# The value products of eight attention tiles: one block on TensorE instead of two

**Trace summary.** How to read it: one execution, slowest core, us unless ns; L and a number is a source line. 1 busy time by engine, 2 the same in 40 slices (tenths; PEclk the granted TensorE clock), 3 DMA queues, 4 the chain that set the end, 5 groups by cost and what they waited for, 6 DMA issues and landing times. The chain is left out here.

```text
span 1281.6 us, 27336 instructions
## 1 busy us (share of the span) xinstructions
PE 1099.9 (86%) x8034; PEld 756.4 (59%) x8042; DVE 1066.4 (83%) x3525; ACT 746.5 (58%) x1513; POOL 296.2 (23%) x756
## 2 busy tenths in 40 slices
PE   2788888894999995487777779999999999999997
PEld 1566666673986663344444346666666666666665
DVE  5688888884886765688888879999999999999996
ACT  1444444350335552222223279999999989999996
POOL 0333344342200001523320032222222222222211
PEclk9899999996899997678888889999999999999999
DMA  6311111120102226223211201111111111111110
GB/s 187 95 54 54 59 58 56 45 75 17 42 27 81 77 82 215 92 81 95 58 52 34 66 19 38 39 44 38 44 39 44 37 45 38 44 38 47 38 47 10
DMA packets 79123, 75.29 MB, mean 59 GB/s; under 512 B 10585, under 2 KB 71538, under 8 KB 78978
## 3 DMA queue, kind: packets, MB, share of 16 engines
q1 hardware_dynamic: 74482, 64.10, 16.0%
q0 software_dynamic: 4496, 9.45, 2.4%
HBM read 42.52 MB, written 31.00 MB: 57 GB/s over the span
## 5 line engine op out<-in xcount | busy, mean ns | idle before, releaser
L1766 ACT ACTIVATE pr<-sm,nmx 128x512 f32<-128x512 f32 x512 | 355.7, 720 | 38.8 <-POOL nmx L1828 32.5
L1779 DVE CUSTOM_DVE_ANT_0 sm<-bank,mask 128x512 f32<-128x512 f32 x512 | 340.7, 684 | 35.6 <-PE bank L1716 25.0
L1735 PE MATMUL bank<-ident,pr 128*128 128x128 f32 x2048 | 319.8, 279 | 12.4 <-ACT pr L1766 7.2
L1735 PEld LDWEIGHTS bank<-ident,pr 128*128 128x128 f32 x2048 | 236.1, 141 | 121.8 <-issue 85.0
L1828 POOL TENSOR_SCALAR nmx<-mx 128x1 f32<-128x1 f32 x512 | 106.3, 208 | 409.6 <-DVE mx L1779 348.0
L1716 PE MATMUL bank<-kx,qx 72*128 72x512 bf16 x512 | 196.4, 384 | 3.1 <-PEq L1238 3.0
L1787 DVE COPY y_all<-bank 128x512 f32<-128x512 f32 x256 | 175.5, 686 | 1.4 <-PE bank L1735 1.4
L1748 ACT COPY y_all<-bank 128x512 f32<-128x512 f32 x256 | 146.1, 571 | 6.9 <-PE bank L1735 6.3
L1678 PE MATMUL bank<-y_all,vpad 128*32 128x256 f32 x2048 | 136.8, 385 | 0.9 <-DVE y_all L1787 0.9
L1345 PE MATMUL bank<-ew,x2T 128*128 128x512 f32 x128 | 81.1, 781 | 23.6 <-DVEq L1544 23.6
L1678 PEld LDWEIGHTS bank<-y_all,vpad 128*32 128x32 f32 x2048 | 53.8, 109 | 63.1 <-issue 40.1
(11 more groups left out here) (282 smaller groups left out, 1777.3 us busy)
## 6 DMA issues: line engine op xcount, KB each, us to landing
qx<-q_d SPq DMA_DIRECT2D x128, 72.0 KB
kx<-k_d SPq DMA_DIRECT2D x128, 72.0 KB
mask<-mirror_d SPq DMA_DIRECT2D x16, 448.0 KB, 9.0
q_d<-parts SPq DMA_DIRECT2D x40, 128.0 KB, 2.4
xr<-xs_d SPq DMA_DIRECT2D x72, 64.0 KB, 1.8
ys_d<-yo SPq DMA_DIRECT2D x72, 64.0 KB, 1.7
xT_d<-xT SPq DMA_DIRECT2D x8, 512.0 KB, 2.6
dec_d<-dec_bc SPq DMA_DIRECT2D x8, 512.0 KB, 2.6
```

Of the source, the lines that this page charges most:

```text
L1735: i = pe.transpose(bank_of(k)[:, kt * P:(kt + 1) * P], pr[:, k % 4, kt * P:(kt + 1) * P], ident[:])
L1766: nc.scalar.activation(pr[:, n % 4], sm[:, n % 4], ACT.Exp, bias=nmx[:, n % 4:n % 4 + 1]).then_inc(D["pr_ok"], 1)
L1779: nc.vector.tensor_tensor_reduce(sm[:, n % 4], banks[n % 3], mask[:, h, first:first + S], 1.0, -3e38, ALU.mult, ALU.max, mx[:, n % 4:n % 4 ...
```

**Timings so far.**

| what | value |
|---|---|
| time, median of 3 runs | 1284.46 us (1283.59 to 1284.87) |
| profiled execution: its own time / its span | 1284.65 us / 1281.6 us |
| busy in the span: TensorE matmul | 1099.9 us (86%) |
| busy: VectorE | 1066.4 us (83%) |
| busy: ScalarE | 746.5 us (58%) |
| busy from 1000 to 1100 us: TensorE, VectorE, ScalarE | 98.48, 93.27, 91.29 us |
| granted TensorE clock from 1000 to 1100 us | 1.00 |

**Computes.**

```python
attn_scores = einsum('bhqd,bhkd->bhqk', q, k) / sqrt(D)
attn_scores = attn_scores * decay_mask[None]
attn_probs = softmax(attn_scores, axis=-1)
out = einsum('bhqk,bhkd->bhqd', attn_probs, v)
out = out.transpose(0, 2, 1, 3).reshape(B, S, H * D)
return einsum('bse,fe->bsf', out, Wo) + bo
```

**Patch.** The second part of the value products moves from step 17 to step 13 of its group, where it follows the first part directly. Nothing else is edited.

```diff
             BACK = 3
             GROUPS = LAST // 8
-            PV_AT = (13, 17)
+            PV_AT = (13, 13)
             SUM_AT = (44, 64 + 12)
```

**After the run.** New time over old: 1.0366, so slower.

The kernel with one block takes 1331.37 us (median of 4 runs, 1330.58 to 1331.72) against 1284.19 us before (1283.59 to 1284.87): 47.2 us more, ratio 1.0366 with a 95% interval from 1.0348 to 1.0384. The profiled execution has a span of 1329.9 us.

What follows compares the result with a forecast made beforehand. It took the attention stage's chain of waits to lie on TensorE, with VectorE almost as loaded and starving at the block. A central 0.52 us per group times 63 adds 33 us, giving 1317 us, range 1294 to 1340.

Steps and rivals of the forecast that it cites:

- TensorE saves a switch of about 0.15 us per group: Attention stage, TensorE: two value blocks in a row save one switch, 10 us over 64 groups if TensorE alone set pace.
- The scores behind the block come 0.85 to 1.0 us later: TensorE behind the joined block, lengthened to about 1.9 to 2.0 us: the next scores come 0.85 to 1.0 us later.
- VectorE has about four operations, 2.4 us, when the block begins, and the change adds none: VectorE at block start: about four operations left, 2.4 us, just covering a 1.0 us block with transposes and scores behind it.
- Only three score banks exist, so TensorE cannot run further ahead: Score banks between TensorE and VectorE: only three exist, so TensorE cannot run further ahead; no separate size given.
- A group becomes 0.4 to 0.7 us longer, central 0.52 us, hence 33 us: Attention stage: each group grows by 0.4 to 0.7 us, central 0.52; times 63 that is 33 us.
- 1.1 to 1.4 us at one block less 0.6 us at two: VectorE's idling per group: 1.1 to 1.4 us at the one block instead of about 0.6 us at two.
- starvation at the block: VectorE at the value block runs out of scores and idles 1.1 to 1.4 us.
- VectorE cannot catch up afterwards because it works at its own pace: VectorE behind the block: an operation every 0.61 us, 7.3 us of about 7.9 us per group, so lost time stays.
- The way to the other side: Score banks full enough that VectorE hardly starves; 0.15 us saved in each of 64 groups gives 1275 us; faster 0.13.

**Why the prediction was right in direction, and where it was off.**

The main cause of the measured loss of 47.2 us: while TensorE runs through all 32 value instructions of a group of eight attention tiles in one block, it makes no scores, and VectorE, which multiplies the scores by the mask, runs dry. VectorE starts an operation every 0.61 us; at the one block its next product comes 2.10 us behind the last operation, 1.49 us late, where it lost 0.18 us and 0.44 us, 0.62 us in all, at two shorter blocks. A group takes 8.97 us instead of 8.19 us. Moving both parts together to the other step left the time at 1333.2 us, so it is the packing and not the place.

- *TensorE saves a switch of about 0.15 us per group.* It saved more, 0.29 us: one block of 1.86 us against two of 1.00 us, and one set of transposes fewer at 0.59 us instead of 0.44 us. The Trainium skill, "TensorEngine Tiling (Array Packing)", section Key Properties, states that changing the tiling mode drains TensorE. The trace agrees: its weight loads stood idle 40.1 us ahead of 126 value blocks before and 21.2 us ahead of 64 after, 0.32 and 0.33 us at each. Nothing of it reached the end, since TensorE then waited 58.6 us ahead of its transposes instead of 12.4 us.
- *The scores behind the block come 0.85 to 1.0 us later.* Right: from the last scores ahead of the block to the first behind it, 1.81 us before and 2.66 us after, 0.85 us more.
- *VectorE has about four operations, 2.4 us, when the block begins, and the change adds none.* This step failed: the change took from this store. With the operation that is running there were four before and three after, and the work left when the block began lasted 1.92 us before (1005.06 us to one step behind 1006.37 us) and 1.46 us after (1006.74 us to one step behind 1007.59 us). The transposes ahead of the block waited for an exponential that ScalarE, held up by a late maximum behind the block before, reached late, and the scores behind those transposes came 0.46 us later against VectorE's own course. Late supply and long block add up: 0.85 + 0.46 = 1.31 us of further delay at this block, from 0.18 us before (a product 0.79 us behind the last, where 0.61 us is the step) to 1.49 us by the same measure, of which the profile's brackets show 1.42 us.
- *Only three score banks exist, so TensorE cannot run further ahead.* The banks, the accumulator memory that the scores go into, were not what held it. Before and after alike, the scores waited just once in the whole run, for 1.0 us, for the maximum that frees their bank. They were late because of their place in TensorE's fixed order, behind the value block and behind waiting transposes.
- *A group becomes 0.4 to 0.7 us longer, central 0.52 us, hence 33 us.* This term was too small: 0.78 us per group, and 63 x 0.78 = 49 us for the stage. Part of that is the smaller store. Part is the sum itself: 1.1 to 1.4 us at one block less 0.6 us at two makes 0.5 to 0.8 us, and no reason was given for the lower figure. The forecast of 1317 us fell short by 14 us; that the time lay inside 1294 to 1340 us owes something to the width of that range. The direction and starvation at the block as the mechanism held.
- *VectorE cannot catch up afterwards because it works at its own pace.* The trace of the changed kernel bears this out: behind the idle time VectorE's operations follow each other every 0.61 us until the next block, and twelve of them with the 1.49 us lost make up the 8.78 us from one block to the next. But a lighter VectorE does not catch up either. With half of its copies left out in both orders, one block still cost 43.2 us more than two (1314.6 against 1271.4 us), as VectorE's idle time at the block grew to 1.97 us. It depends on a ring: maximum, exponential, transposes, the scores behind them in TensorE's order, the next maximum. With transposes and copies four tiles behind the scores instead of three, the idle time at the block fell to 0.68 us and the time to 1293.7 us. Two blocks in that order took 1258.9 us, so 34.8 us of the cost remain. That this rest comes from the block's length against VectorE's store is read from the trace and not tested by itself; nor was ScalarE's load, as it too works without a pause between blocks.
- *The way to the other side, a store that lasts over the block and a gain of 0.15 us per group,* did not come: the store was smaller, not fuller.

A share of busy time would have misled here. Before, TensorE was busy 98.48 of 100 us, and yet the order with transposes one tile later did the same work 25 us faster. The Trainium skill, "Perfetto Trace Analysis", section Identifying the Most-Contended Engine, states that matmul busy time is no good measure of how close a kernel is to its roofline; this trace agrees in so far as 98.48% busy left room for those 25 us.

**What to carry to other kernels.**

Where several engines pass tiles around in fixed orders, filler work on the engine that feeds the others should come in pieces that the others' work in store outlasts, spread apart; batching it to save switches pays only if the others have work for the whole batch. Putting one tile between the two pieces did not spread them enough: with the blocks one step apart the time was still 1328.2 us, against 1284.2 us at four steps. Before trimming an engine's load, look at whether the order of instructions delays what it waits for: issuing every score one tile earlier against transposes and copies was worth 25 us with two blocks, while halving VectorE's copies was worth 12 us.

**What was not expected.**

That nearly all of the loss stays with one tile between the two blocks: 1328.2 us. VectorE idled 0.56 us for the scores behind the first block and then 0.71 us for the transposes behind the second, as its copies and products share one fixed order. And that less work for VectorE made it idle more at the block, 1.97 us against 1.42 us.
